# A graph layer with a gathered table: ring of five chunks, seven consecutive rows of x per partition

### Which function is being tuned?

```
x = x + gnn(layernorm(x), src, dst, edge_weight)
x = x + ffn(layernorm(x))

def gnn(x, src, dst, w):                 # x is normalized here
    agg = segment_sum(w[:, None] * x[src], dst, num_segments=12500)
    h = (1.0 + eps) * x + agg
    return relu(h @ w1 + b1) @ w2 + b2

def ffn(x):                              # shared MLP plus 2 of 4 experts
    shared = mlp3(x, sW1, sb1, sW2, sb2, sW3, sb3)
    gates = softmax(x @ gW + gb); topv, topi = top_k(gates, 2)
    return shared + sum(softmax(topv) * experts(x)[topi])
```

### What was edited?

A partition's seven rows of a chunk become consecutive in HBM (`c p r` in place of `c r p`), for the load from x and the store to xn alike; every row is still written to its own place in xn. The ring has five places, and so the zero fill of its place in agg is wider. In the queue of loads the edge weights come before chunk 1, and the packed weights before chunks 3 and 4. A refill is issued one chunk later. For the first four batches ScalarE computes inv0 before it scales the chunk before. The copy of b2 into the aggregation banks moves from ahead of the slots into slots 2 and 3.

```diff
-RING = 4
+RING = 5
...
         def chunk_of(a, c):
-            return a.rearrange("(c r p) d -> p c r d", p=P, r=R)[:, c]
+            return a.rearrange("(c p r) d -> p c r d", p=P, r=R)[:, c]
...
             nc.scalar.dma_start(chunk_of(xn, c), ring[:, c % RING]).then_inc(xn_stored[c % RING], 16)
-            if c >= 1 and c + RING - 1 < CHUNKS:
-                load_chunk(act, c + RING - 1)
+            if c >= 2 and c + RING - 2 < CHUNKS:
+                load_chunk(act, c + RING - 2)
 
         def raw_act(act, n):
+            if batch(n) and n < FIRST + 2:
+                batch_inv0(act, batch(n))
             if batch(n - 1) and batch(n - 1).chunk is not None:
                 chunk_norm(act, batch(n - 1))
-            if batch(n):
+            if batch(n) and n >= FIRST + 2:
                 batch_inv0(act, batch(n))
...
-        def keep_b2(dve):
+        def keep_b2(dve, n):
 
             dve.wait_ge(weights_landed, 16 * 9)
-            for n in range(2):
-                nc.vector.tensor_copy(p_agg[n][:, KD * WIN:KD * WIN + D], b2)
+            nc.vector.tensor_copy(p_agg[n][:, KD * WIN:KD * WIN + D], b2)
...
             sp.dma_start(base_i[:], base).then_inc(base_landed, 16)
-            load_chunk(sp, 1)
             for n in range(4):
                 sp.dma_start(wts[:, part(T * KT, n, 4)], weight[:, part(T * KT, n, 4)]).then_inc(wts_landed, 16)
+            load_chunk(sp, 1)
             load_chunk(sp, 2)
-            load_chunk(sp, 3)
             for n in range(9):
                 sp.dma_start(wpk[:, part(WCOLS, n, 9)], packed[:, part(WCOLS, n, 9)]).then_inc(weights_landed, 16)
+            for c in range(3, RING):
+                load_chunk(sp, c)
...
                 edge(sources_ahead, dve, t, g, 0)
+                if isinstance(J, int) and 2 <= J < 4:
+                    dve.wait_ge(rows_used, J)
+                    keep_b2(dve, (J - 1) % 2)
...
                 raw_part(dve, FIRST)
-                keep_b2(dve)
                 raw_part(dve, FIRST + 1)
                 supersteps(dve, slot, last_tiles)
```

More of the change, by code:

```diff
@@ L1313, in _ @@
                 centre_dve(dve)
-                keep_b2(dve)
+                for n in range(2):
+                    keep_b2(dve, n)
                 newton_alone(dve, general_batch(FIRST - 1))
```

### Where does the old version spend its time?

One profiled execution on the slowest core, in us unless ns is written; L12 is line 12 of the kernel. 1 busy time (PEld: TensorE's weight loads), 2 busy tenths in 40 slices (PEclk: granted clock), 3 DMA queues, 4 the chain that ended last, 5 costly groups with the idle time before them and its releaser, 6 DMA issues. The chain is left out here.

```text
span 2189.2 us, 47828 instructions
## 1 busy us (share of the span) xinstructions
PE 1897.4 (87%) x13411; PEld 1754.2 (80%) x13411; DVE 1278.9 (58%) x5987; ACT 544.9 (25%) x1818; POOL 1579.0 (72%) x1671
## 2 busy tenths in 40 slices
PE   2867999888999989889888888989898999899887
PEld 2767888887888888788787887888888888888786
DVE  7767666555646555565655556565555556465554
ACT  4343422221212222121222222222222222122222
POOL 7744677777777777777777777777777777777770
PEclk9967999899889888998998999898898898899898
DMA  9853344444444444443444444444444444444440
GB/s 355 263 181 122 113 126 126 120 126 119 127 119 126 126 119 126 120 126 119 127 125 120 121 125 125 120 125 123 122 125 120 125 120 127 119 126 127 119 126 28
DMA packets 150516, 287.42 MB, mean 131 GB/s; under 512 B 32048, under 2 KB 97200, under 8 KB 150480
## 3 DMA queue, kind: packets, MB, share of 16 engines
q0 software_dynamic: 79728, 217.82, 33.9%
q1 hardware_dynamic: 48864, 47.18, 6.7%
q10 hardware_dynamic: 21888, 22.02, 3.1%
HBM read 261.20 MB, written 25.69 MB: 131 GB/s over the span
## 5 line engine op out<-in xcount | busy, mean ns | idle before, releaser
L282 POOL DMA_INDIRECT rows<-xn,idx x1525 | 1447.0, 949 | 472.7 <-issue 455.3
L598 PEld LDWEIGHTS p_agg<-sel,rows 128*128 128x128 f32 x6644 | 861.0, 211 | 296.2 <-issue 135.6
L598 PE MATMUL p_agg<-sel,rows 128*128 128x64 f32 x6644 | 887.6, 296 | 243.1 <-DMA rows<-xn,idx 115.4
L581 DVE TENSOR_SCALAR sel<-iota_f,relc,wc 128x64 f32<-128x64 f32 x1502 | 370.8, 339 | 19.0 <-issue 7.3
L736 DVE TENSOR_TENSOR glog<-p_B,wpk 128x4 f32<-128x4 f32 x98 | 15.9, 162 | 360.6 <-PE p_B L722 360.6
L728 PE MATMUL p_C<-xn2T,wpk 128*128 128x128 f32 x1568 | 226.0, 306 | 0.0
L728 PEld LDWEIGHTS p_C<-xn2T,wpk 128*128 128x128 f32 x1568 | 219.7, 224 | 0.0
L745 ACT ACTIVATE gex<-glog,gmax 128x4 f32<-128x4 f32 x98 | 29.2, 298 | 543.9 <-DVE gmax L740 543.9
L282 POOL DMA_INDIRECT rows<-in_x,src_i x119 | 113.7, 955 | 66.6 <-issue 34.2
L877 DVE TENSOR_TENSOR y<-p_A,agg 128x256 f32<-128x256 f32 x98 | 41.6, 424 | 188.9 <-PE p_A L871 188.9
L722 PE MATMUL p_B<-xn2T,wpk 128*128 128x128 f32 x784 | 135.3, 326 | 0.0
(11 more groups left out here) (112 smaller groups left out, 2208.9 us busy)
## 6 DMA issues: line engine op xcount, KB each, us to landing
rows<-xn,idx POOLq DMA_INDIRECT x1525
xn<-agg ACTq DMA_DIRECT2D x14, 896.0 KB, 5.3
xnt<-xn SPq DMA_DIRECT2D x98, 128.0 KB
xt<-in_x SPq DMA_DIRECT2D x98, 128.0 KB
out<-y SPq DMA_DIRECT2D x98, 128.0 KB
agg<-in_x ACTq DMA_DIRECT2D x10, 896.0 KB, 9.3
agg<-in_x SPq DMA_DIRECT2D x4, 896.0 KB, 12.5
rows<-in_x,src_i POOLq DMA_INDIRECT x119
```

The costliest lines, as they stand in the source:

```text
L282: nc.gpsimd.indirect_dma_start(rows[:, st.par, k, :], None, table, bass.IndirectOffsetOnAxis(at, 0)).then_inc(rows_landed[b], 16)
L581: last = nc.vector.tensor_scalar(sel[:, g, n, :], iota_f[:], edge_node_of(st, g, k), edge_weight_of(st, g, k), ALU.is_equal, ALU.mult)
L598: last = nc.tensor.matmul(bank_[:, c * WIN:(c + 1) * WIN], rows[:, st.par, K0[g] + k, c * P:(c + 1) * P], sel[:, g, k, :], start=(k == 0), ...
```

### How long did it take before?

| | us |
|---|---|
| median of 3 runs | 2185.05 (2182.7 to 2185.7) |
| the profiled execution: time | 2191.06 |
| the profiled execution: span | 2189.2 |
| TensorE busy | 1897.4 (87%) |
| VectorE busy | 1278.9 (58%) |
| ScalarE busy | 544.9 (25%) |
| GpSimd busy | 1579.0 (72%) |

### What did the forecast say?

The prediction took GpSimd's queue of gathers, after its last stall at 228.69 us, to bound the kernel; 4 us from an earlier start less 0.7 for zero fills, about 3.5 us, gave 2181.5 us, range 2173 to 2189.

### Did it help?

About level: a run takes 0.22% less time than it did.

The changed kernel takes 2178.85 us (median; 2174.21 to 2182.67), the kernel before 2183.75 us beside it. The ratio is 0.9978, 95% interval 0.997 to 0.9985: faster by about 4.8 us, with 3.3 to 6.6 us inside the interval. Its profiled execution has a span of 2180.4 us, TensorE busy for 1894.1 us and GpSimd for 1576.4 us, at a mean granted clock of 0.895.

What follows compares the result with a forecast made beforehand.

Steps and rivals of the forecast that it cites:

- GpSimd's queue sets the end, and what counts is when its last stall ends: GpSimd's 1,525 gathers run without a stall from 228.69 us; only bringing forward that gather, stalled 8.17 us for an index copy, counts.
- The stores of xn are not on the path: GpSimd's 16.23 us stall for the stores of xn is followed by a second stall, so quicker stores alone give nothing.
- Two waits of the start go, and the wait passes to chunk 3: At the start, VectorE's 6.03 us and ScalarE's 8.75 us waits go; VectorE waits for chunk 3, landing at 30 to 34 us.
- The scaling of chunks 2 and 3 holds back batch 4, so that the slots gain less than the first aggregation: Two scalings of 3.55 us precede batch 4's inv0: first aggregation 4 to 6 us earlier, the log at 49.60 us only 1 to 5.
- The shift carries through the stretch at the lower clock: After the start no chunk is waited for; TensorE and VectorE pace slots at a clock of 0.67, and the shift carries through.
- The sum, 3.5 us: Whole kernel: 4 us gained less 0.7 us given back, about 3.5 us faster.
- the earlier start: Term for the first slots starting earlier, put at 4 us of gain in the sum.
- the wider zero fills: Zero fills of agg grow from 2.19 us to about 2.7, giving back 0.5 to 1 us, 0.7 in the sum.
- Faster by over 0.2%: Outcome for the whole kernel's time, chance 0.42; within 0.2% had 0.41, slower 0.17.
- The strongest way to the other side: At the start, 7 KB packets crowd gathers or chunk 3 lands after 36 us: about 2191 us; slower had chance 0.17.

### Why was the prediction right, and which term of its sum missed?

The kernel became faster by 4.8 us (ratio 0.9978, 95% interval 0.997 to 0.9985) because its first groups of edges start earlier, and the start is carried to the end. That the start is carried was tested: with the load of chunk 3 held back the fifth group came 11.20 us later and the time rose by 12.4 us. The gain comes only by two things together. With packets of 7 KB the full DMA engines move 389 GB/s in place of 355 between 10 and 20 us. With the new order of the loads and the later refills, which the fifth ring place allows, nothing at the start waits any longer for a store or for weights that it does not yet need. The new layout alone gave a ratio of 1.0007 (0.9993 to 1.0022), the changed kernel with the old layout 1.0004 (0.999 to 1.0017).

**GpSimd's queue sets the end, and what counts is when its last stall ends: right.** The prediction said that the gathers run without a stall once the first gather with an index copied by VectorE has gone out, at 228.69 us before. After the change that gather (the gate, below) goes out at 226.60 us, behind a stall of 8.26 us (8.17 before), and from there to the last gather are 1908.5 us (1910.5 before). Over eight kernels with the same code in that stretch (these two and six variants) it took 1907.4 to 1911.8 us.

**The stores of xn are not on the path: right.** The stall of the first gather that needs them is 16.41 us after, 16.23 before, and the stall for the copied index still stands behind it. After the change that gather goes out 0.08 us behind VectorE's add of the sixteenth group, which it needs too, so an earlier landing of the last store could hardly have moved even this gather.

**Two waits of the start go, and the wait passes to chunk 3: right.** VectorE's 6.03 us for the packed weights and ScalarE's 8.75 us for a store are gone. VectorE waits 3.85 us for chunk 3 and has it at 30.81 us; 30 to 34 us had been forecast. With the old layout it has it at 34.93 us, and that kernel gained nothing. The first aggregation was forecast at 38 or 39 us and runs at 37.55 us. The Trainium skill ("DMA: Bandwidth & Descriptors", Rules for kernel authors) says that loads spread over several issuing engines still share the same 16 DMA engines. The trace agrees: with gathers, loads and stores from three engines under way the DMA share is full (1.03 and 1.04), and the sum is 389 to 392 GB/s.

**The scaling of chunks 2 and 3 holds back batch 4, so that the slots gain less than the first aggregation: right.** The first aggregation gained 5.77 us, the logarithm of batch 4 3.69 us (forecast 1 to 5), and the fifth add (VectorE's fifth addition of an aggregated group of edges to agg) 3.52 us.

**The shift carries through the stretch at the lower clock: right, and tested.** With chunk 3 held back by a wait the fifth add came 11.20 us later than in the changed kernel, the gate 10.83 us, and the time rose by 12.4 us by the two ratios, give or take 3.4 us. In the single profile of the changed kernel only 2.09 us of the 3.52 us are left at the gate: 1.08 us go between the eighth and the ninth add. Before, TensorE was busy through all of 105 to 110 us, and the granted clock was 1.00 until 115 us; after, it was busy for 3.57 us of those five and the clock was 0.86 on average from 110 to 115 us, between its two levels of 1.2 and 2.4 GHz. That this lower clock costs the 1.08 us is not shown: with the copies of b2 put back in front the clock was 0.57 in those five microseconds, and the two adds were only 12.54 us apart, against 12.90 before and 13.98 after. Single executions of kernels alike in this stretch differ by as much. From the fifth add to the gate they need 150.0 to 152.6 us. One needed 146.8 us; its granted clock was 0.95 from 195 to 205 us in place of 0.50.

**The sum, 3.5 us, lies inside the measured interval of 3.3 to 6.6 us, with one term wrong.** It was 4 us for the earlier start less 0.7 us for the wider zero fills, which is 3.3 us, written as about 3.5. The start was worth 3.52 us at the fifth add in place of 4. The term for the zero fills measured nothing. Each does take 2.69 us in place of 2.19, but only two of the six start before the gate (at 214.29 and 222.34 us), and from the first of them to the gate are 12.31 us, before 12.50 us; the other four come behind the gate, where the gathers wait for nothing. So the two errors went against each other, and that the sum came so near was in part luck. Why the time fell by 4.8 us, and not by the 3.52 us of the fifth add or the 2.09 us of the gate in single profiles, cannot be given a cause; the difference from 3.52 us is within the noise. Faster by over 0.2%, which had been given the largest chance (0.42 against 0.41), came true narrowly, with 0.22% (0.15 to 0.3%). The two copies of b2, which had moved to the third and fourth groups (slots 2 and 3 of the code), had been left out of the sum; with them put back in front the ratio was 0.9974 (0.9962 to 0.9987), the same.

**What is not the change.** The two profiled spans lie 8.8 us apart, more than the medians. Of that 2.1 us is the gate, 2.1 us the pace of the gathers (948 ns in place of 949 and their issue), and 4.7 us the stretch behind the last gather (50.0 and 45.3 us). In eight kernels with the same code this last stretch took 43.9 to 50.0 us. The last two terms are scatter.

**The strongest way to the other side** was that the larger packets crowd the gathers, or that chunk 3 lands after 36 us. Neither came: no wait for gathered rows appears at the start, where the first aggregation ends VectorE's chain. Had chunk 3 been late, the time would have followed: held back to 41.70 us, the kernel took 1.0035 (1.0021 to 1.0048) of the time before.

**What stays open.** Taking inv0 ahead of the scaling helped in a way that the sum did not have. With the old order the stores of chunks 0 and 1 go out at 21.57 and 27.14 us in place of 23.78 and 30.92 us, and chunk 3 is there at 33.99 us in place of 30.81 us. That the stores take the load's share of the DMA engines is the likely reading; it was not tried alone, and by the time (0.9984 beside 0.9978) the order makes no difference that can be measured. With the orders of inv0 and of the b2 copies each put back without a measurable loss, what the new layout needs beside it is the order of the loads, the later refills or the fifth ring place; these were not tried one by one. The fifth place also shortens the first zero fill of agg on VectorE, from 4.59 to 3.10 us, but the wait for chunk 3 takes that up. Nor was a cause found for the refill that ScalarE issues behind the fourth add, at 67.00 us in the changed kernel. Its issue took 1.4 to 2.3 us in four of the eight profiles (layout alone, old layout, old order of inv0, copies of b2 in front) and 0.44 to 0.58 us in the others. It holds up the inv0 behind it on ScalarE: with the layout alone it took 1.23 of the 1.81 us of lead that the fourth add still had. Whether it belongs to these kernels or to single executions is not known, so part of what the layout alone fell short of may be this.

### What carries over to other kernels?

Where one engine's queue runs without a gap to the end, find its last stall and the chain that ends it; only what moves that point counts, and a stall that another one follows pays nothing. In a start-up that is bound by DMA, rate and order work together: a faster transfer is lost if its reader waits for another one, and a better order is lost if the load that is now last comes no earlier. Test such a path by moving its start on purpose by more than the scatter: here a first part delayed by 11 us came out as 12 us, give or take 3.4 us, at the end, while the gains in question were as small as the scatter of one execution.

### What did the runs show of the hardware?

With every DMA engine busy, making the packets of the chunks 7 KB in place of 1 KB, and changing nothing else, raised what was moved from 10 to 20 us from 355 to 388 GB/s, and the store of chunk 0 landed after 9.1 us in place of 13.8 us. The load of the packed weights in the same kernel did not come earlier: 34.16 and 34.25 us. The row of that kernel, with the columns of the stretches above:

```profile
10.00:20.00 10.00, 0.37 (x1) 0.08 (x1) 9.80 (x29) 1.46 (x5) 7.87 (x8) 1.00 1.02 388
```

The pace of gathers that follow one another without a stall was 947 or 948 ns in four of the eight profiled kernels and 949 or 950 ns in the other four, which is 2 to 4 us over 1,525 gathers and as large as many of the effects looked for here.
